# A new order of the steps and of the loop's edges, negated means on GpSimd, loads issued by SyncE, large tiles on 64-byte multiples

**Profile.** One profiled execution on the slowest core, in us unless ns is written; L12 is line 12 of the kernel. 1 busy time (PEld: TensorE's weight loads), 2 busy tenths in 40 slices (PEclk: granted clock), 3 DMA queues, 4 the chain that ended last, 5 costly groups with the idle time before them and its releaser, 6 DMA issues.

```text
span 3751.7 us, 96179 instructions
## 1 busy us (share of the span) xinstructions
PE 3675.7 (98%) x34836; PEld 2990.3 (80%) x34836; DVE 2420.4 (65%) x5566; ACT 1707.0 (46%) x3115; POOL 1508.2 (40%) x1589
## 2 busy tenths in 40 slices
PE   7999999999999999999999999999999999999998
PEld 5878878878878878878878878878878878878865
DVE  4566666666666666666666666666666666666675
ACT  4444444444444444444444444444444444444431
POOL 3434434434434434434434434434434434434433
PEclk9999999999999999999999999999999999999999
DMA  3000000000000000000000000000000000000001
GB/s 96 11 14 16 11 14 16 11 14 16 11 14 16 11 14 16 11 14 16 11 14 16 11 14 16 11 14 16 11 14 16 11 14 16 11 14 16 11 27 64
DMA packets 58916, 64.83 MB, mean 17 GB/s; under 512 B 5344, under 2 KB 55808, under 8 KB 58240
## 3 DMA queue, kind: packets, MB, share of 16 engines
q10 hardware_dynamic: 34688, 32.52, 2.9%
q1 hardware_dynamic: 24192, 31.81, 2.6%
HBM read 47.01 MB, written 17.30 MB: 17 GB/s over the span
## 4 chain that ended last, share of the span: by engine, by line
PE 77%; POOL 7%; DVE 7%; issue 5%; ACT 2%; POOLq 1%; DVEq 1%; SPq 0%; DMA 0%; ACTq 0%
PE g L834 24%; PE g L840 13%; PE scores L834 10%; PE g L987 6%; PE scores L937 6%; POOL q_lo L608 4%; PE g L1006 3%; PE g L903 3%; PE scores L997 3%; DVE y_nm L1269 3%; POOL kmx L601 2%; PE g L854 2%; PE scores L971 2%; PE scores L941 2%; PE g L914 1%
## 5 line engine op out<-in xcount | busy, mean ns | idle before, releaser
L777 ACT ACTIVATE prob<-scores 120x1024 f32<-120x1024 f32 x512 | 499.6, 1026 | 481.0 <-PE scores L941 444.1
L1330 DVE SCALAR_TENSOR_TENSOR x<-g,lg_w,x 128x256 f32<-128x256 f32 x1024 | 494.5, 483 | 259.9 <-PE g L834 236.1
L834 PE MATMUL g<-ew_hi,yT_hi 128*128 128x512 f32 x1024 | 428.1, 418 | 0.0
L543 POOL TENSOR_TENSOR y_rstd<-y_mv,eps 128x2 f32<-128x2 f32 x128 | 24.9, 195 | 970.5 <-DVE y_mv L1188 970.5
L613 POOL TENSOR_TENSOR q_lo<-an,q_hi 128x512 fp32r<-128x512 f32 x256 | 326.6, 1286 | 210.3 <-ACT q_hi L806 210.3
L834 PE MATMUL g<-ew_lo,yT_hi 128*128 128x512 f32 x1024 | 404.7, 395 | 0.0
L834 PE MATMUL g<-ew_hi,yT_lo 128*128 128x512 f32 x1024 | 404.1, 395 | 0.0
L1269 DVE TENSOR_REDUCE y_nm<-g 128x4 f32<-128x480 f32 x512 | 301.1, 651 | 110.1 <-PE g L914 110.1
L1269 DVE TENSOR_REDUCE x_nm<-g 128x4 f32<-128x480 f32 x512 | 312.4, 653 | 72.3 <-PE g L903 72.3
L543 POOL TENSOR_TENSOR x_rstd<-x_mv,eps 128x2 f32<-128x2 f32 x64 | 12.5, 196 | 835.7 <-DVE x_mv L1188 835.7
L608 POOL TENSOR_TENSOR q_lo<-q_full,q_hi 128x512 fp32r<-128x512 f32 x256 | 324.9, 1291 | 1.1 <-ACT q_full L711 1.1
(11 more groups left out here) (214 smaller groups left out, 9437.2 us busy)
## 6 DMA issues: line engine op xcount, KB each, us to landing
x_in<-in_x ACTq DMA_DIRECT2D x64, 256.0 KB, 2.9
out<-y_x SPq DMA_DIRECT2D x64, 256.0 KB, 2.1
ctx_in<-in_ctx ACTq DMA_DIRECT2D x128, 120.0 KB, 2.4
wk_s<-in_gu SPq DMA_DIRECT2D x8, 512.0 KB, 4.0
vx<-in_ew SPq DMA_DIRECT2D x2, 1024.0 KB, 5.0
wk_s<-in_wk SPq DMA_DIRECT2D x1, 1024.0 KB, 5.2
prob<-in_wq SPq DMA_DIRECT2D x1, 1024.0 KB, 7.7
wv_s<-in_wv SPq DMA_DIRECT2D x1, 1024.0 KB, 10.3
```

What stands on the lines that cost most here:

```text
L777: a.activation(prob[:, e].rearrange("p o u s -> p (o u s)"), scores[0:NK, banks, :].rearrange("p o c -> p (o c)"), ACT.Exp, scale=scale).t ...
L834: ins = t_.matmul(out_, lhsT[u], rhs[v], start=first and n == 1, stop=last and n == 3 * len(terms))
L1330: ins = v.scalar_tensor_tensor(out=x1[:, t, :], in0=ring.bank(Y_FFN[j])[:, o * D:(o + 1) * D], scalar=lg_w[:, t, 2 * n + o:2 * n + o + 1], ...
```

**Starting point.**

- time, median of 3 runs: 3751.11 us (3750.22 to 3751.85)
- the profiled execution's own time: 3753.66 us
- its span: 3751.7 us
- PE busy: 3675.7 us (98%), 34836 matmuls
- DVE busy: 2420.4 us (65%)
- ACT busy: 1707.0 us (46%)
- POOL busy: 1508.2 us (40%)
- granted clock of PE, mean: 0.997 of full speed
- DMA: 64.83 MB, mean 17 GB/s

**Task.**

```python
# x [64,256,256], ctx [64,120,256]
x = x + tanh(g_xattn[0]) * L0_xattn(layernorm(x), ctx)   # 16 heads of 64, softmax over 120 keys
x = x + tanh(g_ffn[0])   * L0_ffn(layernorm(x))          # softmax gate, threshold 0.1, 8 experts 256x256, dense
x = x + tanh(g_xattn[1]) * L1_xattn(layernorm(x), ctx)   # 16 heads of 16, q, k, v with biases
x = x + tanh(g_ffn[1])   * L1_ffn(layernorm(x))          # top-2 of 8 SwiGLU experts, its output read as BATCH=2 x 256 tokens:
                                                         # 512 tokens of the last two sequences in the kernel's final stage
return x
```

**Change tried.** It does five things. It gives a new ORDER and new orders in ENDS. It lets every engine have its loop edge at another step (the argument edge of run): the hardware loop then runs from that step of a turn to the same step of the next, and the remains of the first and last turns stand outside. It takes the negation of the means of x1 from VectorE (with a drain before it) to GpSimd. Loads of x and of the context within the loop are issued by SyncE, with waits, where ScalarE issued them. It declares the small tiles behind the large ones, so that the large ones begin on multiples of 64 bytes in a partition.

```diff
 ORDER = (
-    ("n_load", 0), ("x_st", 0), ("x_st", 1), ("y_ffn", 0), ("n_stat", 0), ("y_ffn", 1), ("z_hi", 1), ("y_k", 0),
...
-    ("y_maxt", 0), ("n_q", 0), ("n_k", 1), ("n_q", 1), ("y_maxt", 1), ("n_q", 2), ("p_load", 0),
-    ("p_tr2", 0), ("n_q", 3), ("n_max", 0), ("y_st", 0), ("n_max", 1), ("p_gate", 0), ("n_v", 0), ("p_lg", 0),
-    ("n_res", 0), ("n_maxt", 0), ("y_st", 1), ("n_max", 2), ("n_v", 1), ("n_max", 3), ("p_wt", 0), ("y_pv", 0),
-    ("y_mul", 0), ("y_pv", 1), ("y_mul", 1), ("n_maxt", 1), ("p_ctx", 0), ("p_eb", 0), ("y_hi", 0),
+    ("n_load", 0), ("x_st", 0), ("x_st", 1), ("n_stat", 0), ("y_ffn", 0), ("y_ffn", 1), ("z_hi", 1), ("y_ffn", 2),
...
+    ("n_k", 0), ("y_maxt", 0), ("n_q", 1), ("n_k", 1), ("p_tr2", 0), ("n_q", 2), ("y_maxt", 1), ("n_q", 3),
+    ("p_gate", 0), ("n_max", 0), ("y_st", 0), ("n_max", 1), ("p_lg", 0), ("n_v", 0), ("n_maxt", 0), ("n_max", 2),
+    ("y_st", 1), ("n_max", 3), ("n_v", 1), ("n_maxt", 1), ("p_wt", 0), ("y_mul", 0), ("y_pv", 0), ("y_pv", 1),
+    ("p_eb", 0), ("y_mul", 1), ("n_res", 0), ("p_ctx", 0), ("y_hi", 0),
 )
...
-        ident_r, ident_y = sb("ident_r", [P, NPAIR], F32R), sb("ident_y", [P, KD * HR1], F32R)
-        own_head, own_row = sb("own_head", [P, HPM]), sb("own_row", [P, HR1])
...
         y_x3 = sb("y_x3", [P, T, D])
+        ident_r, ident_y = sb("ident_r", [P, NPAIR], F32R), sb("ident_y", [P, KD * HR1], F32R)
+        own_head, own_row = sb("own_head", [P, HPM]), sb("own_row", [P, HR1])
...
             one(2, 1, 3, 2, 0)
-            with eng.Fori(3, B - 1) as i:
-                one(i, i - 1, i + 1, i, i - 2)
+            turn(3, slice(0, at))
+            with eng.Fori(3, B - 2) as i:
+                turn(i, slice(at, None))
+                turn(i + 1, slice(0, at))
+            turn(B - 2, slice(at, None))
             one(B - 1, B - 2, None, B - 1, B - 3, B - 1)
...
+            def n_load(i, _):          # SyncE
+                if not early(i, 3):
+                    x_resd.wait(sp, i, 0)
+                    x_normed.wait(sp, i, 0)
+                    sp.dma_start(x_in[:], x_rows[i]).then_inc(x_loaded.sem, 16)
+
+                    ring.full(sp, i - 2, Y_CTX)
+                    sp.dma_start(ctx_in[:], ctx[i]).then_inc(ctx_loaded.sem, 16)
+
+            def p_load(i, _):
+                if not early(i, 2):
+                    if isinstance(i, int) and i + 1 >= B:
+                        ring.full(sp, i - 1, Y_CTX)
+                    else:
+                        ring.full(sp, i + 1, X_CTX)
+                    sp.dma_start(ctx_in[:], ctx[i]).then_inc(ctx1_loaded.sem, 16)
...
                 g.tensor_tensor(rs[:, 0, :], mv[:, :, 1], eps[:], ALU.add).then_inc(done.sem, 1)
+                if minus:
+                    g.tensor_tensor(y_minus[:], mv[:, :, 0], minus_one[:], ALU.mult)
                 done.wait(pool, i, k + 1)
-                if minus:
-                    stats.wait(pool, i, k_stats + 1)
                 g.tensor_tensor(rs[:, 1, :], rs[:, 0, :], neg_half[:, 0:T], ALU.pow).then_inc(done.sem, 1)
...
-            def minus_mean():
-                dve.drain()
-                v.tensor_scalar(y_minus[:], y_mv[:, :, 0], -1.0, None, ALU.mult).then_inc(y_stats.sem, 1)
...
-            run(dve, {"n_stat": n_stat, "n_norm": n_norm, "p_stat": p_stat, "y_stat3": y_stat3,
+            run(dve, ("y_ffn", 7), {"n_stat": n_stat, "n_norm": n_norm, "p_stat": p_stat, "y_stat3": y_stat3,
```

More of the change, by code:

```diff
@@ new lines @@
+        ("n_load", 0), ("x_st", 0), ("x_st", 1), ("n_stat", 0), ("x_st", 2), ("n_norm", 0), ("x_st", 3), ("x_pv", 0),
+        ("x_mul", 0), ("x_mul", 1), ("x_pv", 1), ("n_ctx", 0), ("x_sum", 0), ("x_pv", 2), ("x_hi", 0), ("n_v", 0),
+        ("n_tr", 0), ("x_hi", 1), ("x_mul", 2), ("x_sum", 1), ("x_hi", 2), ("x_hi", 3), ("x_mul", 3), ("x_pv", 3),
+        ("n_k", 0), ("n_k", 1), ("x_out", 0), ("n_res", 0), ("x_out", 1), ("x_out", 2), ("x_out", 3), ("p_stat", 0),
+        ("n_v", 1), ("n_q", 0), ("n_q", 1), ("p_tr2", 0), ("n_q", 2), ("n_q", 3), ("p_gate", 0), ("n_max", 0),
@@ new lines @@
+        ("p_load", 0), ("n_max", 1), ("p_lg", 0), ("n_maxt", 0), ("n_max", 2), ("p_ctx", 0), ("n_max", 3), ("p_wt", 0),
+        ("n_maxt", 1), ("p_eb", 0),
+    ),
+    1: (
+        ("n_load", 0), ("x_st", 0), ("n_stat", 0), ("x_st", 1), ("y_ffn", 0), ("y_ffn", 1), ("y_ffn", 2), ("y_ffn", 3),
+        ("n_norm", 0), ("y_ffn", 4), ("y_ffn", 5), ("y_ffn", 6), ("n_tr", 0), ("y_ffn", 7), ("y_stat3", 0), ("x_st", 2),
+        ("x_st", 3), ("x_sum", 0), ("x_pv", 0), ("x_mul", 0), ("x_mul", 1), ("y_res", 0), ("x_hi", 0), ("x_pv", 1),
+        ("y_k", 0), ("y_tr3", 0), ("x_hi", 1), ("x_sum", 1), ("x_hi", 2), ("x_mul", 2), ("x_mul", 3), ("x_pv", 2),
+        ("x_pv", 3), ("y_q", 0), ("x_hi", 3), ("y_v", 0), ("n_ctx", 0), ("x_out", 0), ("y_max", 0), ("x_out", 1),
+        ("x_out", 2), ("y_max", 1), ("x_out", 3), ("p_stat", 0), ("n_q", 0), ("n_k", 0), ("y_maxt", 0), ("n_q", 1),
+        ("n_k", 1), ("p_tr2", 0), ("n_q", 2), ("y_maxt", 1), ("n_q", 3), ("p_gate", 0), ("n_max", 0), ("y_st", 0),
+        ("n_max", 1), ("p_lg", 0), ("n_v", 0), ("p_load", 0), ("n_max", 2), ("n_maxt", 0), ("y_st", 1), ("n_max", 3),
+        ("n_v", 1), ("p_wt", 0), ("n_maxt", 1), ("y_mul", 0), ("y_pv", 0), ("n_res", 0), ("y_pv", 1), ("p_ctx", 0),
+        ("p_eb", 0), ("y_hi", 0), ("y_mul", 1),
@@ L102 @@
-    B: (
[L103 to L109, removed]
+        ("x_st", 0), ("x_st", 1), ("m_coef", 0), ("y_ffn", 0), ("y_ffn", 1), ("y_ffn", 2), ("y_ffn", 3), ("y_ffn", 4),
@@ new lines @@
+        ("y_ffn", 5), ("p_load", 0), ("m_coef", 1), ("y_ffn", 6), ("z_hi", 1), ("y_ffn", 7), ("y_k", 0), ("x_st", 2),
+        ("m_load", 0), ("m_zero", 0), ("x_st", 3), ("y_stat3", 0), ("m_stat", 0), ("m_coef", 2), ("x_pv", 0),
+        ("x_sum", 0), ("x_mul", 0), ("x_mul", 1), ("x_pv", 1), ("x_pv", 2), ("x_hi", 0), ("x_sum", 1), ("x_pv", 3),
+        ("y_tr3", 0), ("x_mul", 2), ("z_out", 0), ("x_mul", 3), ("x_hi", 1), ("x_hi", 2), ("y_q", 0), ("x_hi", 3),
+        ("y_res", 0), ("y_v", 0), ("x_out", 0), ("m_norm", 0), ("y_max", 0), ("x_out", 1), ("x_out", 2), ("m_coef", 3),
@@ new lines @@
+        ("y_max", 1), ("x_out", 3), ("m_tr", 0), ("m_ct", 0), ("y_maxt", 0), ("y_maxt", 1), ("p_stat", 0), ("m_tr", 1),
+        ("m_dnb", 0), ("m_bias", 0), ("y_st", 0), ("p_tr2", 0), ("m_gu", 0), ("p_gate", 0), ("p_ctx", 0), ("p_lg", 0),
+        ("m_gu", 1), ("p_wt", 0), ("y_st", 1), ("p_eb", 0), ("y_pv", 0), ("y_mul", 0), ("y_pv", 1), ("y_mul", 1),
+        ("y_hi", 0),
+    ),
+    B: (
+        ("m_sig", 0), ("y_ffn", 0), ("y_ffn", 1), ("z_hi", 1), ("y_ffn", 2), ("y_ffn", 3), ("y_ffn", 4), ("m_sig", 1),
+        ("y_ffn", 5), ("y_ffn", 6), ("y_ffn", 7), ("y_k", 0), ("y_stat3", 0), ("m_gu", 2), ("y_tr3", 0), ("m_sig", 2),
+        ("z_out", 0), ("y_q", 0), ("m_dnw", 1), ("m_gu", 3), ("m_dnw", 0), ("y_v", 0), ("y_res", 0), ("m_dn", 0),
+        ("m_sig", 3), ("y_max", 0), ("m_weights", 2), ("m_dn", 1), ("y_max", 1), ("y_maxt", 0), ("y_maxt", 1),
+        ("m_weights", 3), ("m_gu", 4), ("m_gu", 5), ("m_sig", 4), ("m_sig", 5), ("y_st", 0), ("m_gu", 6), ("y_st", 1),
+        ("y_pv", 0), ("y_mul", 0), ("y_pv", 1), ("y_mul", 1), ("m_gu", 7), ("m_dn", 2), ("m_sig", 6), ("m_sig", 7),
+        ("m_weights", 4), ("y_hi", 0), ("m_gu", 8), ("m_gu", 9),
@@ L110 @@
     ),
     B + 1: (
[L112 to L115, removed]
+        ("m_sig", 8), ("m_dn", 3), ("m_sig", 9), ("m_weights", 5), ("m_dn", 4), ("m_weights", 6), ("m_gu", 10),
@@ L116 @@
+        ("m_gu", 11), ("m_sig", 10), ("m_sig", 11), ("m_gu", 12), ("m_dn", 5), ("m_weights", 7), ("m_sig", 12),
+        ("m_gu", 13), ("m_sig", 13), ("z_hi", 1), ("m_gu", 14), ("m_gu", 15), ("m_dn", 6), ("m_sig", 14), ("m_sig", 15),
+        ("m_dn", 7), ("m_out", 0), ("m_out", 1), ("z_out", 0),
     ),
@@ L299, in flamingo_stack @@
         kT = pair("kT", [P, NPAIR, NK])
-        kmx, half = sb("kmx", [P, NPAIR, 2, NK], F32R), sb("half", [P, 2])
+        kmx = sb("kmx", [P, NPAIR, 2, NK], F32R)
         vx, ones = sb("vx", [P, INNER]), sb("ones", [P, 32])
@@ L321, in flamingo_stack @@
         vx1 = sb("vx1", [P, H * P])
-        turned, y_an, y_sums = sb("turned", [P, HR1, S // 32, 32]), sb("y_an", [P, S // 32, HR1, DH1]), sb("y_sums", [P, HR1, S // 32])
+        turned, y_an = sb("turned", [P, HR1, S // 32, 32]), sb("y_an", [P, S // 32, HR1, DH1])
         y_nm, y_nmT = sb("y_nm", [P, T, P]), sb("y_nmT", [P, S], F32R)
         y_x3 = sb("y_x3", [P, T, D])
+        ident_r, ident_y = sb("ident_r", [P, NPAIR], F32R), sb("ident_y", [P, KD * HR1], F32R)
+        own_head, own_row = sb("own_head", [P, HPM]), sb("own_row", [P, HR1])
+        tg = sb("tg", [P, 4])
+        gate_b_s = sb("gate_b_s", [NE, 1])
+        bqkv1_s = sb("bqkv1_s", [P, 3, KD])
+        neg_half, eps, minus_one = sb("neg_half", [P, TT]), sb("eps", [P, T]), sb("minus_one", [P, T])
+        x_st6, x_mv, x_rstd = sb("x_st6", [P, T, 6]), sb("x_mv", [P, T, 2]), sb("x_rstd", [P, 2, T])
```

(37 more changed lines are left out.)

61 lines of the change are left out of this document (12 added, 49 removed).

**Estimate beforehand.** The prediction took TensorE, busy 3675.7 of 3751.7 us, to bound the kernel, so only its idle time could be won. Its terms summed as 3751.1 - 11 - 3 = 3737 us, range 3708 to 3765.

**Outcome.** New time over old: 0.9871, so faster.

The kernel after takes 3701.59 us (3701.31 to 3703.91) against 3751.32 us, a ratio of 0.9871 with a 95% interval of 0.9858 to 0.9883: 49.7 us or 1.3% faster. The forecast was 3737 us, and 3708 us was the low end of its range.

A forecast was written before the change was run, and what follows sets the result against it.

The forecast's parts named there:

- the ceiling: TensorE, whole loop: the change can only win idle time between its instructions, 25.3 us in the middle, some 30 us over the loop.
- the 7.0 us at the loop's edge: First scores matmuls behind the loop's edge: idle 7.0 us, expected to cost the same elsewhere, gain 0.
- row maxima, 11 us: Row-maximum matmuls (line 903): six gate matmuls ahead of them cover the wait for scaled queries, 13 us, 11 counted.
- The rival of the forecast: New order everywhere: late banks or split operands, half the gain gone, four new waits adding 24 us, about 3768 us; slower 0.23.
- The edge moves, and I expect it to cost the same elsewhere: Loop edge, ahead of the first scores matmuls: moving it wins nothing of their 7.0 us idle time, 0.
- The zeros for the negated means and for the loads: Negation moved from VectorE to GpSimd, load issues taken off ScalarE: TensorE's idle time not behind GpSimd, ScalarE 46% busy; 0 each.
- That for the places of the tiles: Aligned tiles, operands of every engine: no row shows that alignment costs anything, 0.
- The 3 us of gain outside the loop: First 60 us (23.3 us idle) and a stretch near the end (6.6 us): new orders may give back 3 us.

**Why the prediction was wrong.**

The direction was right and the size was not: 14 us were forecast, 49.7 us came.

1. The main cause of the measured gain is the new order as a whole. With the new orders inside and outside the loop and nothing else, the kernel before took 3710.9 us, 39 us of the 49.7 us; the kernel after with the old orders took 3757.3 us and had none of the gain. By the new order a turn is 0.73 us shorter, because TensorE loses less where it changes from one product to another: 2.71 us a turn for 3.47 us. A wait for the scaled queries went (0.30 us), the expert products are broken off once less (0.20 us there and 0.12 us at the softmax sums behind them, of which 0.12 us come back elsewhere), and three other changes gave 0.25 us. Such a change costs 0.09 to 0.22 us where one product uses the whole array and the other a part of it. Within runs of one product the order won nothing.

2. The step that failed first was the ceiling. The forecast took the 25.3 us of idle time that the middle 3000 us show, some 30 us over the loop, for all that can be won, counted 11 us of it, put the 7.0 us at the loop's edge at nothing and gave no term to the rest. In the same 3000 us the changed kernel does 29273 matmuls for 28797, 1.65% more, twice what 25.3 us of idle time hold. The other half was never idle time on the page: it lay under the recorded tails of matmuls, as where the softmax sums started 0.33 us behind an expert product that keeps the next one only 0.23 us and is recorded to last 0.40 us. The term "row maxima, 11 us" measured 18 us (0.30 us in 60 turns); the terms for the other changes of product were missing.

3. The mechanism named for those 11 us was wrong as it stood. The forecast had the gate's matmuls cover the wait for the scaled queries. Moved alone, they covered it (11.9 us of idle time fell to none) and cost 33 us, since their operand yT_lo was not there: 0.80 us lost a turn for 0.29 us won. When that operand is ready was not looked up. In the new order the first key projection (1.7 us of matmuls) stands behind the statistics and the transposes come one query projection earlier; with these two moved as well the gate no longer lost time, but that kernel took 3799.0 us, since the second attention's row maxima and the output products then waited for operands that the key projection had covered. And the gate was not needed: with the steps ahead of the last query projection rearranged and the gate left where it was, the wait was gone too, 0.29 us a turn, and the turn was 0.58 us shorter.

4. The pieces depend on each other. The new order of the first 33 steps alone took 3807.3 us, that of the next 22 steps alone 3824.1 us, that of the last 22 alone 3784.9 us, each slower than 3751 us; the first two together took 3738.7 us. Each of the three puts a consumer ahead of its producer: with the first or the second the second attention's query projection waits 45 or 65 us in the middle of the run, with the last the gate 29 us. The rival of the forecast, late operands at new places, was thus real for each of the three, and none shows as idle time in the whole. Its price, 24 us for four new waits of 0.1 us in a turn, was too low for the pieces: one late operand cost 0.8 to 1.2 us a turn. And it gave 3768 us, above the 3765 us at which the forecast ended its range.

5. "The edge moves, and I expect it to cost the same elsewhere" was wrong. With TensorE's edge alone put back the kernel took 3705.3 us, with all five back 3707.6 us, against 3701.6 us; the turn is 0.13 us longer in both, 8 us over the loop. A compare-and-branch on TensorE lasts 215 ns in the trace at either place. Before, only a few short matmuls were queued ahead of it, and the scores behind it started 0.41 us after the last of them; now it is worked off under a run of twelve products that go on 0.12 us apart. The Trainium skill gives about 108 ns for a compare-and-branch ("Advanced Engine Details and Errata", section "Control Flow Timing"); here it is 215 ns, and the measurement decides.

6. The zeros for the negated means and for the loads held: 3702.7 us with the negation back on VectorE and 3700.9 us with the loads back on ScalarE. That for the places of the tiles was off by a little: against the same order at the old places, the aligned tiles save 0.09 us a turn, 5 us over the loop, mostly at the expert products. Yet they are not the best places. With the small tiles in front again, and by a new one of them 8 bytes off the old places, the kernel took 3695.8 us and its turn is 0.05 us shorter than with the aligned ones.

7. The 3 us of gain outside the loop were not there. The loop's 60 turns save 55.5 us by the trace and the span 51.9 us, a loss of 3.6 us outside (5.8 us against the 49.7 us of the medians). The clock has a part in it that no term of the forecast held. The granted clock of TensorE goes between two levels, 1.2 and 2.4 GHz, and from 60 to 120 us it is full before and 0.91 in the mean after, where TensorE is busy just as long (before first, then after):

```profile
60.00:120.00 60.00, 54.83 (x447) 43.73 (x446) 34.50 (x74) 23.99 (x46) 27.35 (x27) 1.00 0.04 12
60.00:120.00 60.00, 54.68 (x439) 45.25 (x438) 34.08 (x72) 23.81 (x45) 29.48 (x29) 0.91 0.05 19
```

The fall lies in the 14 us from 80 us on, at 0.63 in the mean; in the 20 us ahead of it TensorE was busy 18.4 us in after and 17.1 us before. Over the first 100 us the granted clock is 0.95 before and 0.88 after, an estimated 7 us of full clock; how much of that reached the end is not shown. Still, the new orders of the outer turns are needed: with the old ones beside the new ORDER the kernel took 3727.5 us, and TensorE was busy 253 us of the first 300 instead of 272 us.

What stays open: between the new order alone and the kernel after the turn falls by 0.20 us, and the edges (0.13 us) and the places (0.09 us) account for that within 0.03 us. Why the change to the second attention's queries still loses 0.26 us, and how the places of the tiles act on a product's rate, is not shown.

**What to carry to other kernels.**

On an engine that is 98% busy, count the distances between the starts of its instructions and compare the same change of product in different places; the idle time shown is a lower bound, here half of what the change won. Count such a distance together with the one behind it, since a record can begin early. Before a step is moved ahead to cover a wait, look up when its own operands are ready; in a software pipeline that is tightly interleaved, single moves can all lose while the whole rearrangement wins, so try groups of moves, with the orders outside the loop fitted to them. A piece that loses may still hold its gain under one new wait: look at that wait before the piece is given up. Put a hardware loop's edge inside a long run of queued matmuls.

**What the runs showed of the hardware.**

- TensorE's compare-and-branch takes 215 ns. With the edge of the loop behind a few short matmuls it costs 0.13 us a turn more than inside a run of products 0.12 us apart.
- A change between a matmul over the full array and one over a part of it (some of its rows or columns) costs 0.09 to 0.22 us by the starts, in the old order and the new; most changes between full ones cost 0.02 us at most.
- The first matmul behind the value products (wv_s, 0.43 us apart) is recorded 0.34 us too early and as 0.62 us long. That lifts the mean of its group from 293 to 309 ns and is no loss.
- The same products at other places of the tiles: with large tiles on 64-byte multiples the expert products take 392 ns recorded, otherwise 395 ns, 0.16 us a turn; the products with wo take 281 ns there and at the places of the kernel before, and 278 ns with the query tiles 52 bytes behind a multiple. Shifting two query tiles alone slowed the expert products too. The Trainium skill tells in "SBUF — State Buffer", section "Operand start alignment", which start addresses are legal, and that its runs timed nothing; the times here are those of these kernels alone.
